# Graph and attention block: x through four buffers, the first attention context beside the values, and the last feed-forward quarter in chunks

**Profile.** One profiled execution on the slowest core, in us unless ns is written; L12 is line 12 of the kernel. 1 busy time (PEld: TensorE's weight loads), 2 busy tenths in 40 slices (PEclk: granted clock), 3 DMA queues, 4 the chain that ended last, 5 costly groups with the idle time before them and its releaser, 6 DMA issues. The chain is left out here.

```text
span 2146.4 us, 28790 instructions
## 1 busy us (share of the span) xinstructions
PE 1898.1 (88%) x9514; PEld 1537.4 (72%) x9515; DVE 898.9 (42%) x1793; ACT 635.6 (30%) x1170; POOL 603.3 (28%) x520
## 2 busy tenths in 40 slices
PE   2677989999999998997999989999889898899992
PEld 1343447888888876785779977888667897678881
DVE  8877611111111123646554546322465454562227
ACT  7622111111111120103634642221165265232210
POOL 0000213232323231204622104433364310064432
PEclk9999999999999999998998999999999799999996
DMA  2010402221312365424731100111157011011111
GB/s 57 1 48 24 133 0 89 75 102 73 107 65 76 112 243 146 136 83 120 202 123 35 54 21 1 40 40 40 38 132 218 27 55 54 1 40 40 40 48 48
DMA packets 75590, 160.31 MB, mean 75 GB/s; under 512 B 9867, under 2 KB 24901, under 8 KB 73707
## 3 DMA queue, kind: packets, MB, share of 16 engines
q1 hardware_dynamic: 75472, 158.80, 23.5%
HBM read 103.24 MB, written 55.53 MB: 74 GB/s over the span
## 5 line engine op out<-in xcount | busy, mean ns | idle before, releaser
L578 PE MATMUL ps<-yT,wslot 128*128 128x500 f32 (+1 forms) x576 | 207.8, 361 | 8.6 <-DVE xm L1779 3.6
L828 PE MATMUL ps<-g,adj 125*128 125x512 f32 (+1 forms) x800 | 191.9, 402 | 18.0 <-DVE o_gnn L975 14.5
L579 PE MATMUL ps<-yT,wslot 128*128 128x500 f32 (+1 forms) x576 | 206.2, 358 | 0.0
L580 PE MATMUL ps<-yT,wslot 128*128 128x500 f32 (+1 forms) x576 | 205.8, 357 | 0.0
L828 PEld LDWEIGHTS ps<-g,adj 125*128 125x128 f32 (+1 forms) x800 | 153.0, 192 | 57.0 <-DVE o_gnn L975 16.9
L1811 POOL TENSOR_TENSOR wslot<-mix_landing,wslot 128x512 fp32r<-128x512 f32 x96 | 128.3, 1368 | 212.3 <-ACT wslot L1471 212.3
L1816 POOL TENSOR_TENSOR hidT<-qpT,hidT 128x500 fp32r<-128x500 f32 (+1 forms) x96 | 103.2, 1078 | 189.6 <-DVE hidT L1642 189.6
L362 PE MATMUL ps<-key_hot,row_hot 125*125 125x500 bf16 x430 | 105.5, 384 | 46.5 <-DVE key_hot L333 36.3
L1535 ACT ACTIVATE qpT<-ps,layer_cols 128x500 f32<-128x500 f32 (+1 forms) x96 | 58.3, 610 | 288.6 <-PE ps L580 244.5
L578 PE MATMUL ps<-parts,w 128*128 128x500 f32 (+1 forms) x384 | 136.1, 355 | 6.1 <-DVE bl L947 6.1
L579 PE MATMUL ps<-parts,w 128*128 128x500 f32 (+1 forms) x384 | 136.1, 354 | 0.0
(11 more groups left out here) (274 smaller groups left out, 3719.8 us busy)
## 6 DMA issues: line engine op xcount, KB each, us to landing
mix_landing<-in_L_mix_W SPq DMA_DIRECT2D x16, 1024.0 KB, 5.2
qk_dram<-qk_parts SPq DMA_DIRECT2D x128, 125.0 KB, 2.4
g_dram<-staged SPq DMA_DIRECT2D x40, 256.0 KB, 2.0
u_dram<-staged SPq DMA_DIRECT2D x40, 256.0 KB, 2.0
g_in<-g_dram SPq DMA_DIRECT2D x40, 256.0 KB, 3.4
u_in<-u_dram SPq DMA_DIRECT2D x40, 256.0 KB, 2.7
k_stack<-qk_dram SPq DMA_DIRECT2D x8, 1250.0 KB, 6.5
q_stack<-qk_dram SPq DMA_DIRECT2D x8, 1250.0 KB, 8.4
```

What stands on the lines that cost most here:

```text
L578: nc.tensor.matmul(out, lhs_high, rhs_high, start=first, stop=False)
L579: nc.tensor.matmul(out, lhs_high, rhs_low, start=False, stop=False)
L580: return nc.tensor.matmul(out, lhs_low, rhs_high, start=False, stop=last)
L828: last = nc.tensor.matmul(m.ps[0:counts.shape[1], t % 2, :], counts if exact else counts.bitcast(F32), part if exact else part.bitcast(F32 ...
```

**Starting point.**

| | us |
|---|---|
| profiled execution | 2148.25 |
| its span | 2146.4 |
| TensorE busy (matmuls) | 1898.1 (88%) |
| VectorE busy | 898.9 (42%) |
| ScalarE busy | 635.6 (30%) |
| GpSimd busy | 603.3 (28%) |

**Computes.**

```python
xn = layernorm(x)
# four experts, two graph convolutions each; the two with the highest gates count
x = x + sum_of_top_2(gate[e] * expert_e(xn))  + mixer(xn)
x = x + shift_unit(layernorm(x))

def mixer(x):                       # DEPTH = 2 layers, 8 heads of 64, 256 features
    for i in range(2):
        y = layernorm(x, ln1_g[i], ln1_b[i])
        q, k, v = y @ Wq[i] + bq[i], y @ Wk[i] + bk[i], y @ Wv[i] + bv[i]
        qp, kp = exp_features(q, proj[i]), exp_features(k, proj[i])
        ctx = einsum('hnm,hnd->hmd', kp, v)
        o = einsum('hmd,hnm,hn->hnd', ctx, qp, 1 / (qp @ kp.sum(rows)))
        x = x + o @ Wo[i] + bo[i]
        y = layernorm(x, ln2_g[i], ln2_b[i])
        x = x + gelu(y @ W1[i] + b1[i]) @ W2[i] + b2[i]
    return x
```

**Patch.** x is loaded into four buffers in the space of the finished experts' staging, from the end of expert 0 on. The context of the first head pair is summed tile by tile, its last three value tiles at its side; eight of the first pair's key scores move between the key and query products, with one PSUM bank. VectorE sums v in place of GpSimd. The loops over the two layers are unrolled on TensorE, ScalarE and VectorE. z has four tiles in place of ten. In the last quarter the hidden chunks 0 and 1 come first, then output tiles 0 to 3, hidden chunk 2, and the other tiles; beside them go the next layer's projection, norm, transposes and key weights, or in the last layer the addition of the experts' sum and its statistics.

```diff
+        def x_tile(t):
+            return staged[:, t // 2 % 2, t % 2]
...
                 def load_x(t):
-                    if t:
-                        sp.wait_ge(out_added, 1 * T + t)
+                    if t >= X_RING:
+                        sp.wait_ge(out_added, T + t - X_RING + 1)
...
+                        if e == 0 and t >= T - X_RING:
+                            load_x(t - (T - X_RING))
                         if e == 1:
-                            if t >= 2:
-                                load_x(t - 2)
+                            if X_RING <= t + 1 < T:
+                                load_x(t + 1)
...
-    SLOT = [0, 1, 0, 0] + [1, 2, 3, 0] * (QUARTERS // 2)
+    SLOT = [0, 1, 0, 0] + [1, 2, 3, 0] + [1, 0, 3, 2]
...
-        z = o
+        z = place("z", [P, 4, D], F32, at_v + 2 * SLOT_BYTES)
...
+        FIRST_KEY = NQ + 4
+        KEYS_IN_QK = [[(0, n - FIRST_KEY)] if n >= FIRST_KEY else [] for n in range(2 * NQ)]
+        LATE = T - (2 * NQ - FIRST_KEY)
+        KEYS_IN_V = {(0, 2 * n + 1): [(0, T - LATE + n)] for n in range(LATE)}
+        KEYS_IN_V.update({(t, 1): [(1, t - 1 if t < 6 else t)] for t in range(1, T)})
+        KEYS_IN_V[5, 3] = [(1, 5)]
...
         def key_bank(j, t):
-            return 6 + t % 2 if j < EARLY else (2, 5)[t % 2]
+            return 0 if j == 0 else 6 + t % 2 if j < EARLY else (2, 5)[t % 2]
...
+        WEIGH_AT, WEIGHED_FIRST = 6, 6
+        CONTEXT_TILES = {7: (0, 1, 2), 8: (3, 4, 5, 6), 9: (7,)}
...
+                def first_context(i, t):
+
+                    if t == 0:
+                        pe.wait_ge(k_exp, i * NT + T)
+                    pe.wait_ge(v_weighted, weighed(i, 0, t))
+                    for c in range(4):
+                        last = nc.tensor.matmul(m.ps[:, 3, c * VW:(c + 1) * VW], kp[0][:, t, c * 128:(c + 1) * 128],
+                                                v[:, t, c // 2, :], start=(t == 0 and c == 0), stop=(t == T - 1 and c == 3))
...
                     query_scores(i, 0, 0)
                     query_scores(i, 0, 1)
-                    pe.wait_ge(v_sum_ready, i * (T - 1) + (T - 1))
+                    first_context(i, T - 2)
+                    pe.wait_ge(v_sum_ready, i + 1)
                     nc.tensor.matmul(m.ps[:, 4, 0:D], eps_rows[:], v_sum[:].rearrange("p h c -> p (h c)"), start=True, stop=True).then_inc(eps_summed, 1)
-                    for c in range(4):
-                        context_part(i, 0, c)
-                    pe.wait_ge(eps_context_ready, i + 1)
+                    first_context(i, T - 1)
...
+                    b = QUARTERS - 1
+                    first_half(b, 0)
+                    first_half(b, 1)
+                    if i + 1 < DEPTH:
+                        turn_projection(i + 1)
+                    second_half(b, 0, 4)
+                    first_half(b, 2)
+                    second_half(b, 4, 6)
+                    if i + 1 < DEPTH:
+                        turn_rows(i + 1, 0, 0)
+                    second_half(b, 6, T)
+                    if i + 1 < DEPTH:
+                        pe.wait_ge(projT_ready, i + 2)
+                        pe.wait_ge(ff_added, (i + 1) * FT_ALL)
+                        turn_rows(i + 1, 0, 1)
...
+                            if c == 1 and b == QUARTERS - 1 and i + 1 < DEPTH:
+                                act.wait_ge(ff_summed, i * FT_ALL + (QUARTERS - 1) * T)
+                                weight_high(i + 1, WK)
...
+                    if i + 1 < DEPTH:
+                        root, scale_and_shift = norm_rows(i + 1, 0)
+                        root(0)
+                        scale_and_shift(0)
+                        root(1)
+                        root(2)
+                        scale_and_shift(1)
...
+                    def add_ff(b, t0, t1):
+                        for t in range(t0, t1):
+                            vec.wait_ge(ff_summed, i * FT_ALL + (b * T + t + 1))
+                            nc.vector.tensor_tensor(xm[:, t, :], xm[:, t, :], m.ps[0:P, t % 2, :], ALU.add).then_inc(ff_added, 1)
+                            if b == QUARTERS - 1:
+                                vec.drain()
+                                if i + 1 == DEPTH:
+                                    vec.wait_ge(gnn_loaded[t % 4], stacks_loaded + 32 * (t // 4 + 1))
+                                    nc.vector.tensor_tensor(xm[:, t, :], xm[:, t, :], z[:, t % 4, :], ALU.add).then_inc(m.gnn_added, 1)
+                                    vec.drain()
+                                nc.vector.bn_stats(st[:, t, :], xm[:, t, :])
...
+                    b = QUARTERS - 1
+                    hidden_high(b, 0)
+                    hidden_high(b, 1)
+                    if i + 1 < DEPTH:
+                        keep_projection(i + 1)
+                    vec.drain()
+                    add_ff(b, 0, 4)
+                    vec.drain()
+                    if i + 1 < DEPTH:
+                        norm_stats(i + 1, 0, 0)
+                    hidden_high(b, 2)
+                    if i + 1 < DEPTH:
+                        norm_group(i + 1, 0, 0)
+                    add_ff(b, 4, 6)
+                    if i + 1 < DEPTH:
+                        split_group(i + 1, 0, 0)
+                    add_ff(b, 6, 8)
+                    vec.drain()
+                    if i + 1 < DEPTH:
+                        norm_stats(i + 1, 0, 1)
+                        norm_group(i + 1, 0, 1)
+                    add_ff(b, 8, T)
...
-                vec.wait_ge(m.gnn_loaded, 32)
                 for t in range(T):
-                    v.tensor_tensor(y[:, t, :], y[:, t, :], m.gnn[:, t, :], ALU.add)
-                vec.drain()
-                emit_norm_stats(nc, vec, std_made, var_ready, 1, y, st, mv, rstd, std)
+                    last = v.bn_aggr(mv[:, t, :], m.mixer_stats[:, t, :])
+                last.then_inc(var_ready, 1)
```

More of the change, by code:

```diff
@@ L980, in _ @@
                             vec.drain()
-                            vec.wait_ge(x_loaded, 32 * (t + 1))
-                            nc.vector.tensor_tensor(o[:, t % 2, :], o[:, t % 2, :], x_tile[:], ALU.add)
+                            vec.wait_ge(x_loaded[t % X_RING], 32 * (t // X_RING + 1))
+                            nc.vector.tensor_tensor(o[:, t % 2, :], o[:, t % 2, :], x_tile(t), ALU.add)
                         if e:
@@ L1026, in stage_mixer, with norm_col, b1_col @@
         all_cols = sb("all_cols", [128, DEPTH * CW])
[L1027 to L1030, removed]
+        qk_bias = sb("qk_bias", [128, 2, DEPTH, K])
+        def norm_col(i, a, k):
+            at = (a * DEPTH + i) * K + k
+            return all_cols[:, at:at + 1]
+        def b1_col(i, f):
+            at = 6 * DEPTH * K + i * FT + f
+            return all_cols[:, at:at + 1]
         rows = sb("rows", [P, 3, D])
@@ L1133, in stage_mixer @@
         EARLY = 2
-        EARLY_KEYS = [(j, t) for j in range(EARLY) for t in range(T)]
-        FIRST_KEYS, LAST_SLOT = 2 * K, T * K
+        FIRST_KEY = NQ + 4
[4 more added lines that the diff above has]
+        KEYS_IN_V[5, 3] = [(1, 5)]
         def early_keys(t, k):
-            return [key for n, key in enumerate(EARLY_KEYS)
-                    if FIRST_KEYS + n * (LAST_SLOT - FIRST_KEYS) // len(EARLY_KEYS) == t * K + k]
+            return KEYS_IN_V.get((t, k), [])
         def keys_within(t):
@@ L1144, in key_bank, with weighed @@
         def key_bank(j, t):
-            return 6 + t % 2 if j < EARLY else (2, 5)[t % 2]
-        DIAG_BANK, V_BANK = (3, 2, 1), (0, 4)
+            return 0 if j == 0 else 6 + t % 2 if j < EARLY else (2, 5)[t % 2]
+        WEIGH_AT, WEIGHED_FIRST = 6, 6
+        CONTEXT_TILES = {7: (0, 1, 2), 8: (3, 4, 5, 6), 9: (7,)}
+        WEIGHED = T - WEIGHED_FIRST + 1 + PAIRS - 1
+        def weighed(i, j, t):
+            return i * WEIGHED + (max(t - WEIGHED_FIRST + 1, 0) + 1 if j == 0 else T - WEIGHED_FIRST + 1 + j)
+        DIAG_BANK, V_BANK, TURNED_BANK = (3, 2, 1), (4, 5), 2
         DIAG_STEPS = 2 * NQ + 1
@@ L1151, in turn_home @@
         def turn_home(half, n, width):
-            if half or n < 2 * K:
+            if half:
                 return n % 4, slice(0, width)
+            if n < 2 * K:
+                return (4, 5, 6, 7, 2, 3, 0, 1)[n], slice(0, width)
             return (n - 2 * K) // 2, slice((n - 2 * K) % 2 * width, ((n - 2 * K) % 2 + 1) * width)
@@ L1201, in _ @@
                     load_block(WV)
[L1202 to L1205, removed]
+                    store_parts(0, 2, range(2))
+                    sp.wait_ge(qk_stored[0], stored(0, i))
+                    load_stack(0, 0)
+                    store_parts(0, 2, range(2, K))
+                    sp.wait_ge(qk_stored[1], stored(0, i))
+                    load_stack(0, 1)
                     for c in range(len(CHUNKS)):
@@ L1239, in turn_rows @@
                         n = g * K + k
-                        if n >= 4:
+                        if half and n >= 4:
```

(121 more changed lines are left out.)

196 lines of the change are left out of this document (102 added, 94 removed).

**Outcome.** Change in run time: -3.3%.

The changed kernel took 2080.67 us (median of four runs, 2078.46 to 2081.78), the kernel before 2151.8 us in the same sessions: a ratio of 0.9674, 95% interval 0.965 to 0.9699, so about 70 us less. The span fell from 2146.4 to 2076.6 us.

The account below looks back on a forecast made before the run. TensorE was taken to set the end in the stretches changed, except the last 40 us, one VectorE chain. Gains of 17 + 22 + 13 + 12 less 4 gave 60 us: 2090 us predicted, 2068 to 2115, faster at 0.93.

Parts of the forecast that it names:

- x in four buffers: Experts' sum: 205 matmuls took 66.0 us, 49 at the undisturbed pace; four buffers should return about 17 us.
- First context beside the values: End of the value stage: beside v at full clock, 80 context matmuls take about 9 us, most waits go; 22 us.
- key scores moved among the projections: Keys and queries: eight key scores through one bank add ScalarE and VectorE turns, perhaps 2 us a layer; 4 us cost.
- Boundary: Between the layers: norm, transposes and next key weights move beside the last quarter; idle 11.5 us and some clock go, 13 us.
- Entry: Start of the first layer: it has nothing to hide behind and stays as it was.
- Tail: Last VectorE chain: experts' additions and statistics, with first pieces and drains, leave it; about 12 us.
- The feared way to a slower kernel: In-order queues bind, TensorE stalls some 3 us at a time and loses clock, unrolled loops add fetch waits; 2165 us, chance 0.04.

**Why the prediction was nearly right, and which terms were off.**

**The outcome.** The change took 70 us off (ratio 0.9674, interval 0.965 to 0.9699; 2080.67 us), where a gain of about 60 us to 2090 us had been forecast. The main cause is that TensorE stopped waiting and stopped running at half clock in three places: about 19 us in the experts' sum, about 40 us from the keys to the end of attention over both layers (23.5 net up to the attention, 16.0 within it), and 7 us at the layer boundary. Another 11.65 us left the VectorE chain behind the last matmul, and 5.66 us were lost entering the mixer. That the total came within 10 us of the forecast is partly luck: 16.0 us in the attention that it had not counted were offset in part by 6 us too much at the boundary and 5.66 us lost at the entry.

**x in four buffers: 17 us forecast, 18.65 in the trace, right.** Sizing 205 matmuls at the pace of the stretch without x loads was the right method. The four buffers alone, in the kernel before, made it 20 us faster (2132.9 against 2152.74 us, ratio 0.9906).

**First context beside the values: 22 us, less 4 for key scores moved among the projections, forecast; 23.5 measured.** From the first key product to the first transposed query features the layers gained 10.8 and 12.7 us. Eighty contexts took 17.18 us at a granted clock of 0.50 before and run at 0.12 us each now. Put back behind the values, with VectorE still summing v, they also ran at full clock and the stretch was only 0.9 us longer. So the place beside the values, which the forecast tied to full clock, saves no TensorE work and was not needed for it. What went is the idle time and the half clock: before, TensorE was busy 1.21 of 4 us between 1113 and 1117 us, because GpSimd's last four additions into the sum of v came late, and the clock was 0.50 behind it. In the three kernels with the old order (the one before, that with x in four buffers alone, that with loops unrolled alone) this wait was 1.94 to 3.88 us in both layers, and the mean clock from the query scores ahead of it to the attention 0.55 to 0.60. That the wait alone caused the low clock was not shown: the run meant to bring it back, with the context behind the values and v summed on GpSimd, had a wait of 0.41 us and full clock. It took 2103.63 us, so by experiment these edits together account for 23 us of the change, in this stretch and in the attention; the rest of the 40 us is read from the traces.

**Attention: nothing forecast, 16 us measured. This is the term that was missing.** The prediction followed the low clock only through the context and counted no stall in the stage behind it. In the first 16.5 us of the attention the clock was 0.72 and 0.71 before, 1.00 after, and block 0 fell from about 41 and 42 to 35.2 us. With the context put back behind the values the clock there was 0.79, attention took 129.4 us, and the kernel 2091.1 us, 10 us more than the whole change. In the kernel before, the half clock of the context ended 2.4 us into the first layer's attention; then VectorE took 4.02 us for a shift of query scores that usually takes 0.16 us, beside ten GpSimd additions, TensorE waited 3.07 us for the query features, and half clock came again (0.50 from 1145 to 1149 us). With the context put back the same happened on a smaller scale: operations of 0.16 and 0.37 us took 0.88 and 2.39 us beside the additions, TensorE waited 2.20 us, and the clock was 0.50 behind it. After the change the additions begin 3.7 us behind the first transpose of query features, and no wait in the first 16.5 us is over 0.28 us. That the additions are the cause is argued from these times, since no run moved them alone. Unrolled loops gave a part as well: alone they made the kernel before 9 us faster (ratio 0.9958), since a 0.15 us delay ahead of each shift of the query scores vanished (about 2 us a layer) and, in one layer of the trace, the slow stretch was shorter, which was not shown to come from unrolling.

The Trainium skill, TensorE: Matmul & The Clock Gate, section HAM oscillation — how this bites in real kernels, describes waits for a DMA that leave the work behind them at half clock. The trace of the changed kernel agrees where TensorE waits 3.18 us for a load in the last quarter, with 0.50 behind it; the waits in the attention were for ScalarE, 2.20 us the longest with the context put back, and 0.50 followed them too.

**Boundary: 13 us forecast, 7.05 measured. This term was too large.** The idle time around the boundary went, 28.8 of 30 us being busy. But the prediction forgot what the next layer's load would meet in its new place: the projection's load stood in the DMA queue behind the next key weights and was issued at 1478.4 us, TensorE was ready for it at 1480.8 us and waited 3.18 us in the middle of the last quarter, and the stretch behind was granted half clock (0.50 in one 4 us stretch). The transposes of the norm also still take TensorE's time, 16 matmuls in 1.6 to 1.9 us per group.

**Entry: no change forecast, 5.66 us lost.** The projection's transposes went to the head of TensorE's queue and waited 10.20 us for their load, which had been hidden behind the row transposes before; and z of four tiles puts the second group's norm behind the first group's splits. Moving the projection back brought the entry from 24.22 to 21.96 us, so its load counts for about 2.3 us. The other 3.4 us are not divided: that run also added a wait of 3.40 us on VectorE ahead of the second group's norm. Its time, 2077.37 us, is not clear of 2080.67.

**Tail: 12 us forecast, 11.65 measured, right.** The experts' additions and the statistics fit beside the last output tiles; that layer's feed-forward part grew by 1.21 us.

**The feared way to a slower kernel**, stalls of the in-order queues on single-bank key scores and on instruction fetches, did not come: keys and queries grew by 6.01 and 3.45 us for eight more key scores each (about 0.47 us a score, 3.8 us), TensorE's idle time there by only 1.46 and 0.86 us against the 2 us a layer forecast, and the kernel before with its loops unrolled was faster. A stall of 3 us with half clock behind it did come, but from the projection's load and not from the score bank.

**What to carry to other kernels.**

Where TensorE's clock falls behind a stall, follow the low clock to where it recovers, and then look for a second stall: what other engines run at the start of the next stage can stop TensorE again (here ten GpSimd additions beside VectorE). Before a product or transpose is moved ahead, look up when its load is issued in the DMA queue; an early place at the head of an in-order engine turns a hidden load into a wait. An engine's work that leaves the critical stage should be judged by what the engine then does at the start of the next one.

**What the runs showed of the hardware.**

A VectorE operation on 125 rows of two numbers took 4.02 us while GpSimd ran ten additions of 125x512 in 12.32 us, against 0.16 us when GpSimd was idle; with the context put back behind the values, two operations of 0.37 us together took 2.39 us in the same company. Reductions that read PSUM kept their 0.67 to 0.69 us there. The Trainium skill, SBUF — State Buffer, section SBUF: two separate sides, says that the two engines share a pair of ports as an exclusive lock, for which a VectorE operation with two inputs in SBUF waits until a GpSimd instruction that reads SBUF is done. The traces agree that VectorE's work was delayed. But one addition takes 1.23 us (12.32 / 10), and the 4.02 us operation ended only with the last of the ten (1143.63 and 1143.62 us); with x in four buffers alone a like one took 4.17 us and also ended with the last (1132.40 and 1132.38 us). Why these waited for the whole row, and shorter ones in the run with the context put back did not, the runs leave unexplained.

The same 80 context matmuls, without a gap, kept the clock that they began with: 17.18 us at half clock behind the wait of 3.21 us, and 9.12 us at full clock behind a wait of 0.41 us, in the run with the context behind the values and v summed on GpSimd.

A wait whose value is worked out in a rolled loop showed as 0.15 us of idle time ahead of the operation, 38 times in one layer's attention (5.9 us); unrolled it was gone.
